# Linear attention: one VectorE sum over all products, the division read from PSUM

**Profiler page.** How to read it: one execution, slowest core, us unless ns; L and a number is a source line. 1 busy time by engine, 2 the same in 40 slices (tenths; PEclk the granted TensorE clock), 3 DMA queues, 4 the chain that set the end, 5 groups by cost and what they waited for, 6 DMA issues and landing times.

```text
span 1507.1 us, 34377 instructions
## 1 busy us (share of the span) xinstructions
PE 1247.7 (83%) x9065; PEld 1085.9 (72%) x9066; DVE 908.9 (60%) x2565; ACT 762.6 (51%) x2531; POOL 868.7 (58%) x909
## 2 busy tenths in 40 slices
PE   4327999999999937699999996338999999999936
PEld 4327999999999926365555565237999999999925
DVE  4895444444444447499999997894444444444446
ACT  3404555556555546454444434304555555555555
POOL 0005777677667622498888890006777677767522
PEclk8758999999999976699999998758999999999976
DMA  7511111111111153000000001201111111111165
GB/s 185 170 80 31 45 46 44 44 46 46 44 42 48 41 148 88 1 1 1 0 0 0 1 1 43 70 1 38 44 46 44 44 46 44 44 42 48 37 178 168
DMA packets 83278, 78.79 MB, mean 52 GB/s; under 512 B 11424, under 2 KB 72480, under 8 KB 82848
## 3 DMA queue, kind: packets, MB, share of 16 engines
q1 hardware_dynamic: 65824, 42.04, 9.7%
q0 software_dynamic: 17408, 36.24, 8.5%
HBM read 47.28 MB, written 30.97 MB: 52 GB/s over the span
## 4 chain that ended last, share of the span: by engine, by line
PE 25%; issue 13%; DVE 9%; DVEq 4%; POOL 4%; ACT 3%; DMA 1%; POOLq 0%; ACTq 0%; SPq 0%
PE psum L450 7%; PE psum L453 6%; PE psum L461 6%; DVEq L1018 3%; POOL kv L776 2%; PE psum L518 2%; POOL x L783 1%; DVE hot_place L973 1%; ACT squares L651 1%; DVE ln L1071 1%; DVE ln L1027 1%; PE psum L497 1%; DVE wide L1138 1%; POOL wide L789 1%; ACT slot_sq L628 1%
## 5 line engine op out<-in xcount | busy, mean ns | idle before, releaser
L1042 DVE TENSOR_TENSOR act_t<-silu,psum 128x512 f32<-128x512 f32 x272 | 186.7, 686 | 293.5 <-ACT silu L623 293.3
L754 POOL DMA_INDIRECT out_dram<-slot_out,scatter_now x272 | 269.7, 992 | 162.2 <-DVE slot_out L1047 74.5
L747 POOL DMA_INDIRECT slot_h<-h_dram,gather_now x272 | 275.6, 1013 | 86.7 <-issue 70.8
L450 PE MATMUL psum<-slot_ht,ln 128*128 128x128 f32 x2176 | 298.9, 281 | 14.3 <-DVE ln L1027 11.1
L453 PE MATMUL psum<-slot_ht,ln_t 128*128 128x128 f32 x2176 | 289.1, 276 | 0.0
L461 PE MATMUL psum<-w_down,act_t 128*128 x2176 | 287.6, 275 | 1.2 <-DVE act_t L1042 1.2
L450 PEld LDWEIGHTS psum<-slot_ht,ln 128*128 128x128 f32 x2176 | 265.9, 193 | 30.3 <-DVE ln L1027 30.3
L453 PEld LDWEIGHTS psum<-slot_ht,ln_t 128*128 128x128 f32 x2176 | 266.5, 193 | 0.0
L461 PEld LDWEIGHTS psum<-w_down,act_t 128*128 128x128 f32 x2176 | 264.8, 192 | 1.6 <-issue 1.6
L623 ACT ACTIVATE silu<-psum 128x512 f32<-128x512 f32 x272 | 161.8, 595 | 174.7 <-PE psum L453 174.7
L1027 DVE COPY ln<-w_gate 128x512 f32 x272 | 115.1, 424 | 133.1 <-PE psum L453 129.2
(11 more groups left out here) (186 smaller groups left out, 1733.3 us busy)
## 6 DMA issues: line engine op xcount, KB each, us to landing
wide<-out_dram SPq DMA_DIRECT2D x64, 264.0 KB, 3.2
h_dram<-h SPq DMA_DIRECT2D x32, 256.0 KB, 2.2
slot_h<-h_dram,gather_now POOLq DMA_INDIRECT x272, 2.6
out_dram<-slot_out,scatter_now POOLq DMA_INDIRECT x272, 2.3
out_x<-x SPq DMA_DIRECT2D x16, 256.0 KB, 3.1
w_gate<-in_wg SPq DMA_DIRECT2D x1, 2048.0 KB, 8.1
w_up<-in_wu SPq DMA_DIRECT2D x1, 2048.0 KB, 12.5
w_down<-in_wd SPq DMA_DIRECT2D x1, 2048.0 KB, 16.9
```

The source lines that it names most:

```text
L450: pe.matmul(psum[:, 1 + u % 2, c * P:(c + 1) * P], gate_now[:, u % 2, c * P:(c + 1) * P], slot_ht[:, u % 2, :], start=True, stop=True)
L747: pool.indirect_dma_start(out=slot_h[:, u % 4, :], out_offset=None, in_=h_dram[:, :], in_offset=bass.IndirectOffsetOnAxis(ap=gather_now[:, ...
L754: pool.indirect_dma_start(out=out_dram[:, :], out_offset=bass.IndirectOffsetOnAxis(ap=scatter_now[:, u:u + 1], axis=0), in_=slot_out[:, u ...
L1042: dve.tensor_tensor(act_t[:, u % 2, :], silu[:, u % 2, :], psum[:, 3 + u % 2, :], ALU.mult).then_inc(act_done, 1)
```

**Old kernel.**

- time, median of 3 runs: 1506.19 us (1504.38 to 1506.80)
- the profiled execution: its time / its span: 1509.09 us / 1507.1 us
- busy over the span: PE 83%, DVE 60%, ACT 51%, POOL 58%
- 640 to 700 us (attention): busy of 60 us: PE 58.54, DVE 57.86, ACT 29.98, POOL 57.38
- 700 to 760 us: PE 54.85, DVE 59.21, ACT 29.05, POOL 51.01
- 760 to 820 us: PE 54.99, DVE 58.71, ACT 28.70, POOL 50.15
- granted TensorE clock in these three: 1.00, 1.00, 0.95 of full speed

**Task.**

```python
q, k, v = phi(proj(Wq, bq)), phi(proj(Wk, bk)), proj(Wv, bv)   # phi = elu + 1
def step(carry, inp):                       # chunks of 128 tokens
    S, z = carry
    scores = where(tril, einsum('bqd,bkd->bqk', qi, ki), 0)
    num = einsum('bqk,bkd->bqd', scores, vi) + einsum('bqd,bde->bqe', qi, S)
    den = sum(qi * (cumsum(ki) + z), -1)
    return (S + einsum('bkd,bke->bde', ki, vi), z + ki.sum(1)), num / den
```

**Modification.** DVE's reduction takes all 1152 products at once and Pool's step `halve` is gone. The sum with the carried part is written to PSUM bank 7 instead of SBUF, and the reciprocal and the division read it there, so TensorE writes that bank for the next tile only after the division. In both mixtures SyncE joins the barrier of the routing stage before it waits for the stores of h, and waits for them before the next barrier.

```diff
@@ SyncE, ffn
+                end_stage(sp, stage)
                 for p in range(2):
                     sp.wait_ge(h_stored[p], 8 * (off + GROUPS))
-                end_stage(sp, stage)
                 end_stage(sp, stage + 1)
@@ TensorE, attention, read_state
                     wait(pe, state_ready, i)
-                    wait(pe, total_done, i)
+                    wait(pe, att_ready, i)
@@ GpSimd, attention
-                def halve(i, u):
-                    pool.wait_ge(read_done, 3 * i + 3)
-                    pairs = read[:, u % 2, :].rearrange("p (n d) -> p n d", d=HD)
-                    pool.tensor_tensor(pairs[:, :, 0:HD // 2], pairs[:, :, 0:HD // 2], pairs[:, :, HD // 2:HD], ALU.add).then_inc(halved, 1)
-                staggered(pool, TILES, CHUNK_TILES, [(17, halve), (14, products), (14, add_bo)])
+                staggered(pool, TILES, CHUNK_TILES, [(14, products), (14, add_bo)])
@@ VectorE, attention
                 def reduce_sums(i, u):
-                    dve.wait_ge(halved, i + 1)
-                    wait(dve, att_ready, i - 1)
-                    dve.tensor_reduce(intra[:, u % 2, :], read[:, u % 2, :].rearrange("p (n d) -> p n d", d=HD)[:, :, 0:HD // 2],
+                    dve.wait_ge(read_done, 3 * i + 3)
+                    wait(dve, total_done, i - 1)
+                    dve.tensor_reduce(intra[:, u % 2, :], read[:, u % 2, :].rearrange("p (n d) -> p n d", d=HD),
                                       AX.X, ALU.add).then_inc(reduced, 1)
                 def add_inter(i, u):
-                    dve.tensor_tensor(intra[:, u % 2, :], intra[:, u % 2, :], psum[:, 7, 0:HEADS * HV], ALU.add).then_inc(total_done, 1)
+                    dve.tensor_tensor(psum[:, 7, 0:HEADS * HV], psum[:, 7, 0:HEADS * HV], intra[:, u % 2, :], ALU.add).then_inc(total_done, 1)
                 def invert(i, u):
-                    both = intra[:, u % 2, :].rearrange("p (h e) -> p h e", h=HEADS)
+                    both = psum[:, 7, 0:HEADS * HV].rearrange("p (h e) -> p h e", h=HEADS)
                 def divide(i, u):
-                    both = intra[:, u % 2, :].rearrange("p (h e) -> p h e", h=HEADS)
+                    both = psum[:, 7, 0:HEADS * HV].rearrange("p (h e) -> p h e", h=HEADS)
```

**Estimate beforehand.** VectorE was taken to bound the attention turn, with TensorE close behind. Savings of 3 us (turns), 10 (shift) and 5 (barriers) summed to 18 us, giving 1488 us, expected between 1476 and 1500.

**Effect.** The edit hardly moved the run time (-0.24%).

| | before | with the change |
|---|---|---|
| time, median of 11 runs each | 1506.19 us | 1502.16 us (1500.12 to 1505.92) |
| ratio | 1 | 0.9976, 95% interval 0.9966 to 0.9986 |
| profiled execution: time / span | 1509.09 / 1507.1 us | 1500.18 / 1498.3 us |
| attention stage, first statistic to end of last addition (timeline) | 315.46 us | 311.47 us |

The kernel is faster by 0.24%, about 4 us, where 18 were forecast; 1502.16 us lies above the range of 1476 to 1500. The profiled execution after is one of the shortest of its eleven, and the one before is longer than any of its eleven (1503.75 to 1508.02), so the spans overstate the gain, and the ratio is used.

The account below looks back on a forecast made before the run.

Parts of the forecast that it names:

- The attention change, for which 13 us were forecast: Attention stage: two savings together, 3 us from the turns of 64 tiles and 10 us from the shift instruction.
- VectorE bounds the turn; the division is held by Pool: Attention turn: VectorE busy 57 to 59 of 60 us; division, 0.98 us, waits for Pool's halving, should cost about 0.28.
- Net 0.05 us per turn, 3 us over 64 tiles: Attention turn: division saves 0.70 us, longer reduction costs 0.61, PSUM access may add 0.05; about 3 us over 64 tiles.
- 0.05 for operands in PSUM: Small VectorE steps of the attention turn: reading and writing PSUM may add 0.05 us.
- The shift, 1.5 us eight times, of which 10 us were counted: Attention, once in eight tiles: the 1.84 us shift mostly issues before Pool's next products; 12 us saved, 10 counted.
- The barrier: 5 us: After routing in both mixtures: most of VectorE's 2.8 and 3.7 us waits for SyncE goes, 5 us saved.
- The way to the other side: Attention: Pool's products still hold the division, reduction paid in full, 39 us more, 1540 us; slower by over 0.2%: 0.07.
- the forecast's remark that TensorE allows little more than 3 us: Attention turn: TensorE, busy 55 to 58 of 60 us, allows little more than the net gain of about 3 us.

**Why the prediction was wrong.**

**The main cause.** The change takes a wait away from VectorE and gives it nearly as much work, and VectorE is the engine that bounds the attention turn. Freeing the division was worth about 13 us: with the division reading PSUM and Pool's halving kept, the ratio to the kernel before was 0.9880 (1488.46 us), against 0.9967 (1502.60 us) with only the barrier moved. Moving the other half of the sum to VectorE costs about 14 us (ratio 0.9976 with it, 0.9880 without). What is left of the measured 4 us is the barrier, which alone gives 0.9967. The attention change, for which 13 us were forecast, nets nothing that these runs can tell from zero; its stage is 1.4 us shorter than with the barrier alone moved (312.88 to 311.47).

**VectorE bounds the turn; the division is held by Pool.** Both steps of the forecast held. With one operand in PSUM the division ran in 0.28 us during Pool's halving; with both in SBUF and no halving, it took 0.279. The Trainium skill ("SBUF — State Buffer", section "Who interferes with whom") states that a VectorE instruction with two SBUF inputs contends with a GpSimd instruction that reads SBUF, and one with at most one SBUF input (outside the two-port modes) does not. The trace agrees with both halves: 0.98 us ending just behind the halving, and 0.28 us in the midst of it.

**Net 0.05 us per turn, 3 us over 64 tiles: this step failed.** The forecast took the durations of one steady turn, 0.70 us off the division against 0.61 more for the reduction and 0.05 for operands in PSUM, and multiplied the rest by 64. The durations were right: 0.70 off the division, 0.60 on the reduction (1.343 us; 1.35 forecast). No row had shown the 0.05; the addition grew by 13 ns and the division by 1. In steady turns the net was 0.03 us, 4.30 to 4.27. What failed was to take one steady turn for all 64. In the eight tiles between the second and the third shift, the old code ran at 3.95 us per turn, with Pool busy without a gap and divisions of 0.43 to 0.76 us instead of 0.98, and there the new one needs 4.21: these eight tiles took 32.53 us with the barrier alone moved and 35.67 after, a loss of 3.1. In the last turns both take about 4.05. The hold was not one price; it shrank where Pool's and VectorE's turns lay otherwise to each other.

**The shift, 1.5 us eight times, of which 10 us were counted: this step failed too.** The small instruction that forms the shift of the layer norm, once in eight tiles, was to be issued before Pool's next products and so be free. It was: it takes 0.17 us every time. But of the eight shifts only five were held for 1.84 to 1.93 us before; the other three took 0.17 to 0.44. And where they were held, the turn fell by 1.35 us (6.87 to 5.52), but the eight tiles around it only by 0.6 to 0.7 where TensorE's clock was full (37.01 to 36.35). VectorE's holds had covered waits that now lie open: 0.46 us at the top of its loop, where the turn grows from 4.31 to 4.79, and 0.56 us for the exponentials, behind a table load of 1.28 us on ScalarE. That such waits were covered is read from the two traces; no run took them away by themselves. The four full stretches of eight tiles that begin with a held shift gained 5.1 us together, against the kernel with the barrier alone moved; behind the fifth, at the end of the stage, nothing was gained.

**What the forecast had no term for: TensorE's clock.** Some 1.9 of these 5.1 us go with it. With the barrier alone moved the granted clock was 0.95 in three of the four stretches, and after the whole change it was 1.00 in all four; eight tiles of the old code took 37.65 us at 0.95 and 36.99 to 37.01 at 1.00. In the turn of the held shift TensorE waits 1.5 us for VectorE's phi, and the clock fell just behind such a wait. But it did not fall behind every one, so that the held shift brought it down is not shown.

**The barrier: 5 us.** The mechanism held; the size was somewhat too large. VectorE's two waits for SyncE behind the routing fell from 2.8 and 3.7 us to 2.3 and 0.8, by 3.4 together, so little was won in the first mixture and most in the second. The move alone gave a ratio of 0.9967 (0.9955 to 0.998), 3 to 7 us: that its middle is 5 does not confirm the 5.

**The way to the other side**, a division still held while the longer reduction is paid in full, did not come: no division in the trace after took over 0.29 us. Nor did TensorE hide the gain, and the forecast's remark that TensorE allows little more than 3 us was wrong. With half of the sum left out the plain turn went down to 4.06 us and the kernel to 1485.81 us, so it was VectorE's reduction that held the turn at 4.27; TensorE, busy 58.36 us of 60 in that run, is the next bound.

**What to carry to other kernels.**

When a change removes a wait from the bounding engine and adds work to it, try each part alone: here one part (reading the division's operand from PSUM) was worth 13 us, and the other (summing without Pool) cost 14. A wait's length in one steady turn is not its price in the whole stage; list it for all turns, and before counting it as won look at what it covers, such as a loop's start or another engine's table load. Before two stages are compared, compare TensorE's granted clock in them. An engine that works off the critical path (Pool, 0.6 us of VectorE's work per turn for free) should keep that work.

**What the runs showed of the hardware.**

The same attention code settled into two rhythms: 3.95 us per turn, with Pool without a gap, and 4.30, with the division held until the halving ends; the second sets in after a turn of 5.9 us with the shift and then lasts. The stage changed by 2.6 us (315.46 to 312.88) with unchanged code, and the trace puts this down to TensorE's granted clock: half of full speed at 616 to 626 us and again about 636 to 640 in the longer one, where six matmuls took 3.79 us instead of 2.17. Later, eight tiles of the same code took 37.65 us at a clock of 0.95 and 37.01 at 1.00, though VectorE bounds the turn. Writing and reading PSUM instead of SBUF in VectorE's small steps cost almost nothing once Pool's halving was gone: the addition took 306 ns instead of 293, the division 280 instead of 279. A reduction to 144 sums took 738 ns for 576 elements and 1343 for 1152, 1.05 ns for each further element.
